# Shared expert of a cross-attention and mixture-of-experts kernel: three blocks of down products moved behind the last routed tile

### What is the reference?

```python
def _mlp(x, w_fc, w_proj):
    return jnp.square(jax.nn.relu(x @ w_fc.T)) @ w_proj.T          # 128 -> 512 -> 128
...
probs = jax.nn.softmax(flat @ router_w.T, axis=-1)
topk_p, topk_i = jax.lax.top_k(probs, TOP_K)
...
for e in range(E):
    out = out + _mlp(flat, w_fc[e], w_proj[e]) * combine[:, e:e + 1]
out = out + _mlp(flat, shared_fc, shared_proj)
x = x + out
```

### What does the change do?

The first half's hidden blocks get a buffer of their own (`hid_first`). Only block 0's down products stay ahead of the first tile; blocks 1 to 3 come behind the second half's up products at the end. The transposes of the first group of rows, and ScalarE's read of them, move ahead. On VectorE the square of the first tile moves ahead of `weigh(1)`. The second half's down products go by query tile, each in a bank of its own, and are added tile by tile. SyncE's store of the first three tiles also waits for the first half's base sum.

```diff
+        hid_first = sb("hid_first", [P, FT, S], F32)
...
+        def downs(i):
+
+            return i + 1
+
+        def hid_of(u):
+
+            return hid_first[:, u, :] if u < FT else hid[:, u % HSLOTS, :]
...
+        SHARED_BANK = (5, 5, 5, 5, 6, 7, 3, 4)
+
+        def shared_ps(t):
+
+            at = t * P if t < TB else 0
+            return ps[:, SHARED_BANK[t], at:at + P]
...
             sp.wait_ge(total_done, 1)
+            sp.wait_ge(base_done, 1)
             sp.dma_start(out_v[:, 0, 0:early, :], x2[:, 0:early, :]).then_inc(out_done, 16)
             load_y(sp, 1, 0)
...
+            read_group(0)
+            gap_exps(1)
             copy_rows(NT - 2)
             copy_rows(NT - 1)
-            gap_exps(1)
-            read_group(0)
...
             assign()
+            square(block_of(0))
             weigh(1)
-            square(block_of(0))
             square(block_of(1))
-            add_shared(0, TB, 1)
             square(block_of(2))
             nets(1)
             for u in range(block_of(3), LAST_BLOCKS + FT):
                 square(u)
                 if u == block_of(FIRST_ADDED):
-                    add_terms(0, 0, SETS[0][1], 1)
+                    add_terms(0, 0, SETS[0][1])
+            add_shared(0, TB, NTILE + 1)
+            dve.wait_ge(base_done, 1)
+            for t in range(TB - 1):
+                add_shared(TB + t, TB + t + 1, NTILE + 2 + t)
             half = TB + TB // 2
-            add_shared(TB, half, NTILE + 2)
-            add_shared(half, NT, NTILE + 3)
-            add_terms(1, SETS[0][1], half, 2)
-            add_terms(1, half, NT, 3)
+            dve.wait_ge(base_done, TB)
+            add_terms(1, SETS[0][1], half)
+            add_shared(NT - 1, NT, NTILE + 1 + TB)
+            dve.wait_ge(base_done, 1 + TB)
+            add_terms(1, half, NT)
...
             def down_shared1():
 
-                pe.wait_ge(base_done, 1)
                 pe.wait_ge(xgt_read, NG)
-                for f in range(FT):
-                    pe.wait_ge(square_done, LAST_BLOCKS + f + 1)
-                    for t in range(TB):
...
+                pe.wait_ge(y_read, NTILE)
+                pe.wait_ge(square_done, LAST_BLOCKS + FT)
+                for t in range(TB):
+                    for f in range(FT):
+                        ins = pe.matmul(shared_ps(TB + t), lhsT=hid_of(LAST_BLOCKS + f)[:, t * P:(t + 1) * P],
+                                        rhs=w[:, 0, FF + f * P:FF + (f + 1) * P], start=(f == 0), stop=(f == FT - 1))
+                    ins.then_inc(down_done, 1)
...
             logits(NT - 1)
+            transpose_group(0)
             down_shared(0, 1)
             ranks(1)
-            down_shared(1, 2)
-            transpose_group(0)
-            down_shared(2, FT)
             up(0)
             up(1)
...
             down(NTILE - 1)
             up_shared(1, 0, FT)
+            down_shared(1, FT)
             down_shared1()
```

More of the change, by code:

```diff
@@ L306, in norm_ps @@
             return ps[:, 3, 0:P] if q == NT - 2 else ps[:, MISC_BANK, 0:P]
-        def shared_ps(b, t):
-            return ps[:, 5 if b == 0 or t < TB // 2 else 6, t * P:(t + 1) * P]
+        SHARED_BANK = (5, 5, 5, 5, 6, 7, 3, 4)
+        def shared_ps(t):
+            at = t * P if t < TB else 0
+            return ps[:, SHARED_BANK[t], at:at + P]
         def rows_of(a):
@@ L367, in _ @@
                         used = NE + before_x if before_x < EXTRA[0] else TILE0[1] + NE + before_x - EXTRA[0]
-                        sp.wait_ge(down_done, downs(block_of(used)))
+                        sp.wait_ge(down_done, downs(used))
                     if n_th >= 2:
@@ L651, in weigh @@
             def weigh(i):
-                act.wait_ge(down_done, downs(block_of(i)))
+                act.wait_ge(down_done, downs(i))
                 if i == YSLOTS:
@@ L906, in square @@
                 dve.wait_ge(relu_done, u + 1)
-                if u >= HSLOTS:
-                    dve.wait_ge(down_done, downs(u - HSLOTS))
-                dve.tensor_tensor(hid[:, u % HSLOTS, :], r[:, u % RSLOTS, :], r[:, u % RSLOTS, :], ALU.mult)\
+                if u >= HSLOTS + FT:
+                    dve.wait_ge(down_done, downs(u - HSLOTS - FT))
+                dve.tensor_tensor(hid_of(u), r[:, u % RSLOTS, :], r[:, u % RSLOTS, :], ALU.mult)\
                     .then_inc(square_done, 1)
             def add_shared(first, last, done):
-                b = first // TB
                 dve.wait_ge(down_done, done)
-                bank = ps[:, 5 if b == 0 or first % TB < TB // 2 else 6, :].rearrange("p (t d) -> p t d", d=D)
-                dve.tensor_tensor(x2[:, first:last, :], bank[:, first % TB:first % TB + last - first, :],
-                                  x2[:, first:last, :], ALU.add).then_inc(base_done, 1)
+                bank = ps[:, SHARED_BANK[first], 0:(last - first) * D].rearrange("p (t d) -> p t d", d=D)
+                dve.tensor_tensor(x2[:, first:last, :], bank, x2[:, first:last, :], ALU.add).then_inc(base_done, 1)
             residual(NT - 2)
@@ L932, in _, with add_terms @@
             square(3)
-            def add_terms(b, first, last, base):
+            def add_terms(b, first, last):
                 dve.wait_ge(y_in_done[b], 16 * TOPK * (1 + b))
-                dve.wait_ge(base_done, base)
                 at = SETS[b][0]
@@ L1181, in down_shared @@
                     for t in range(TB):
-                        ins = pe.matmul(shared_ps(0, t), lhsT=hid[:, f % HSLOTS, t * P:(t + 1) * P],
+                        ins = pe.matmul(shared_ps(t), lhsT=hid_first[:, f, t * P:(t + 1) * P],
                                         rhs=w[:, 0, FF + f * P:FF + (f + 1) * P], start=(f == 0 and t == 0),
@@ L1238, in down @@
                 for f in range(FT):
-                    last = pe.matmul(ps[:, Y_BANK[i % 2], 0:D], lhsT=hid[:, u % HSLOTS, f * P:(f + 1) * P],
+                    last = pe.matmul(ps[:, Y_BANK[i % 2], 0:D], lhsT=hid_of(u)[:, f * P:(f + 1) * P],
                                      rhs=wt[:, FF + f * P:FF + (f + 1) * P], start=(f == 0), stop=(f == FT - 1))
```

### Where does the old version spend its time?

How to read it: one execution, slowest core, us unless ns; L and a number is a source line. 1 busy time by engine, 2 the same in 40 slices (tenths; PEclk the granted TensorE clock), 3 DMA queues, 4 the chain that set the end, 5 groups by cost and what they waited for, 6 DMA issues and landing times.

```text
span 142.8 us, 3075 instructions
## 1 busy us (share of the span) xinstructions
PE 129.8 (91%) x1042; PEld 111.1 (78%) x1042; DVE 83.0 (58%) x218; ACT 74.6 (52%) x154; POOL 76.0 (53%) x125
## 2 busy tenths in 40 slices
PE   6996798988988798998999999999999999999930
PEld 2543577786876778764899999999999999996730
DVE  0659998697888879267658344332333333632633
ACT  3116647495764658536436565555555565554400
POOL 4285695020211566784017877877787885556200
PEclk9999999999999999999999999999999999999996
DMA  3845596459740001016847811794868505600242
GB/s 108 223 160 172 155 279 187 150 138 264 215 140 13 0 5 38 19 57 169 249 172 223 266 64 38 206 330 185 282 201 250 218 28 178 221 20 5 7 177 92
DMA packets 15246, 21.08 MB, mean 148 GB/s; under 512 B 1890, under 2 KB 11238, under 8 KB 15232
## 3 DMA queue, kind: packets, MB, share of 16 engines
q1 hardware_dynamic: 13184, 18.28, 43.4%
q0 software_dynamic: 1472, 2.14, 4.4%
q10 hardware_dynamic: 576, 0.47, 1.0%
HBM read 16.20 MB, written 5.60 MB: 153 GB/s over the span
## 4 chain that ended last, share of the span: by engine, by line
PE 74%; DVE 6%; issue 5%; DMA 4%; POOL 4%; ACT 4%; POOLq 0%; ACTq 0%; DVEq 0%
PE ps L1226 19%; PE ps L1239 19%; PE ps L1077 9%; PE ps L973 5%; PE ps L1061 5%; PE ps L1049 4%; PE ps L1043 3%; ACT p_area L574 3%; DMA g_area<-y_dram 3%; PE ps L1182 3%; PE ps L1211 2%; POOL slots_dram L529 2%; DVE s_max L751 2%; DVE p_area L759 2%; DMA y_dram<-x_area,g_area 2%
## 5 line engine op out<-in xcount | busy, mean ns | idle before, releaser
L909 DVE TENSOR_TENSOR hid<-n_area 128x512 f32<-128x512 f32 x38 | 26.4, 695 | 35.4 <-ACT n_area L640 35.3
L543 POOL DMA_INDIRECT y_dram<-x_area,g_area x30 | 32.9, 1097 | 12.6 <-ACT x_area L656 6.7
L640 ACT ACTIVATE n_area<-ps 128x512 f32<-128x512 f32 x38 | 22.6, 596 | 18.8 <-PE ps L1226 17.0
L529 POOL DMA_INDIRECT slots_dram<-rows,slot x16 | 16.6, 1035 | 12.7 <-DVE rows L825 7.3
L1077 PE MATMUL ps<-v_area,p_area 128*128 128x72 f32 x160 | 19.0, 273 | 0.0
L1077 PEld LDWEIGHTS ps<-v_area,p_area 128*128 128x128 f32 x160 | 18.6, 192 | 0.0
L1239 PE MATMUL ps<-w,hid 128*128 128x128 f32 x128 | 16.9, 275 | 0.0
L1226 PE MATMUL ps<-v_area,w 128*128 128x128 f32 x128 | 16.7, 276 | 0.0
L656 ACT ACTIVATE x_area<-ps,g_area 128x128 f32<-128x128 f32 x30 | 11.0, 367 | 8.9 <-PE ps L1239 8.9
L1239 PEld LDWEIGHTS ps<-w,hid 128*128 128x128 f32 x128 | 15.6, 192 | 0.0
L1226 PEld LDWEIGHTS ps<-v_area,w 128*128 128x128 f32 x128 | 15.4, 192 | 0.0
(11 more groups left out here) (149 smaller groups left out, 174.7 us busy)
## 6 DMA issues: line engine op xcount, KB each, us to landing
p_area<-w_all SPq DMA_DIRECT2D x14, 512.0 KB, 4.7
w<-w_all SPq DMA_DIRECT2D x9, 512.0 KB, 3.7
g_area<-slots_dram SPq DMA_DIRECT2D x7, 264.0 KB, 3.6
slots_dram<-empty SPq DMA_DIRECT2D x1, 1122.0 KB, 8.9
slots_dram<-empty SPq DMA_DIRECT2D x1, 858.0 KB, 8.6
x_area<-x SPq DMA_DIRECT2D x2, 256.0 KB, 3.4
y_dram<-x_area,g_area POOLq DMA_INDIRECT x30
g_area<-y_dram SPq DMA_DIRECT2D x2, 192.0 KB, 4.6
```

The lines of the kernel that those rows point to most:

```text
L529: pool.indirect_dma_start(out=slots_dram, out_offset=bass.IndirectOffsetOnAxis(ap=slot[:, k, q:q + 1], axis=0), in_=rows[:, q, k, :], in_o ...
L543: pool.indirect_dma_start(out=y_dram, out_offset=bass.IndirectOffsetOnAxis(ap=xg[:, i, ID:ID + 1].bitcast(U32), axis=0), in_=y_sb[:, i % Y ...
L640: act.activation(r[:, u % RSLOTS, :], ps[:, UP_BANK[u % UPBANKS], :], ACT.Relu).then_inc(relu_done, 1)
L909: dve.tensor_tensor(hid[:, u % HSLOTS, :], r[:, u % RSLOTS, :], r[:, u % RSLOTS, :], ALU.mult)\
```

### How long did it take before?

| What | Number |
|---|---|
| median of three runs (lowest to highest) | 144.1 us (143.99 to 144.22) |
| profiled execution, own time | 144.8 us |
| its span in the trace | 142.8 us |
| mean granted TensorE clock, share of full speed | 0.991 |
| TensorE busy (matmul) | 129.8 us, 91% |
| VectorE, ScalarE, GpSimd busy | 83.0, 74.6, 76.0 us |
| squares (L909), 128x512, 38 of them | 695 ns each |
| loads of groups (L355), issue to landing | 3.0 / 3.6 / 5.1 us (least, median, most) |
| chain that ended last | TensorE 74%, VectorE 6%, DMA 4% |

### Faster or slower?

Slower: a run takes 0.62% more time than it did.

The kernel after takes 144.99 us (median of 16 runs, 144.68 to 145.52) against 144.05 us before (16 runs, 143.60 to 144.79): ratio 1.0062, 95% interval 1.0046 to 1.0079. It is 0.94 us slower.

What follows compares the result with a forecast made beforehand. From 73 us to the last tile's down products TensorE was taken to bound the kernel, then SyncE's late load the tail: 144.1 - 1.4 (lead kept) + 2.6 (later load) = 145.3 us, range 144.5 to 146.1.

Steps and rivals of the forecast that it cites:

- Three blocks fewer ahead of the first tile: TensorE's list before the routed tiles: three shared blocks leave, about 2.7 us; about 2.4 us left after waiting for block 0's square.
- The second set's rows take part of it back: Second set's sends and loads start some 0.95 us later, so TensorE waits for its first group; 1.4 us of lead remain.
- The load behind SyncE's wait lands about 2.6 us later: Tail: SyncE loads its last terms only after the base sum and early store, landing 2.4 to 2.8 us later, say 2.6.
- The query-tile order of the second half is hidden under this: Tail: adding the second half's down products by query tile costs nothing beyond the late load of the last terms.
- Nothing else ends late in the tail: Tail: VectorE's last additions wait for SyncE's load, 4.4 us from its issue, and nothing else ends later than they do.

### Why was the prediction right, and where it wasn't?

The main cause of the 0.94 us that the kernel lost is its end, where SyncE's load of the last terms waits for products that were moved behind the last routed tile. The change brings TensorE to the end of the last routed tile 1.75 us sooner, but from there to the end of the span it takes 15.76 us instead of 12.92. VectorE's first addition of the last terms starts 11.35 us behind the last tile instead of 8.81, because SyncE's load of them now waits for the base sum of the first half, which ends behind the three moved blocks: it leaves 7.48 us behind the last tile instead of 4.42, and the addition follows 0.52 us faster (3.87 against 4.39 us). Another 0.30 us is the addition of the last query tile, which now stands between the two additions of terms. The sum is -1.75 + 2.54 + 0.30 = +1.09 us in the traces; the medians of the runs differ by 0.94 us.

Step by step:

- **Three blocks fewer ahead of the first tile, 2.4 us left after the wait for the first square.** Right: at the first down product the lead is 2.51 us, and TensorE waited 0.19 us for that square.
- **The second set's rows take part of it back, 1.4 us of lead remain.** The mechanism was right and the size off. Counted from the logits, the sends started 0.68 us later and the loads behind them 0.59 us, instead of 0.95 both; the first group landed in 3.43 us, and TensorE waited 0.49 us for it; 1.75 us of lead remained. This term was mis-sized by 0.35 us.
- **The load behind SyncE's wait lands about 2.6 us later.** Right: 2.54 us, made of 3.06 us later and 0.52 us faster.
- **The query-tile order of the second half is hidden under this.** Wrong by 0.30 us: VectorE takes its list in order, and the last tile's addition stood behind the terms that had come late.
- **Nothing else ends late in the tail.** The sum put the whole 2.6 us on the wait. It sets the end, but two other gates stood behind it that the sum didn't have. In the profiled execution the last scatter of results started 3.85 us behind the last tile instead of 2.12, so the terms could not have been loaded before 6.1 us behind it. And the moved products lengthen TensorE's own list: with the load put ahead of the wait, two of three traces ended through them, and the first addition of the terms started 9.32 us behind the last tile, still 0.51 us later than before the change. So that kernel took 144.35 us, and not the 142.5 that are left if 2.5 us for the wait come off.

What made the scatters late was VectorE's square. A scatter that starts within a square runs up to 1.48 us instead of 0.98, and then ends 0.85 or 0.86 us behind the square's end. With TensorE up to 2.5 us ahead and the sends of the second set not sooner, GpSimd began with more results waiting, and met squares more often: 12 of the 30 scatters took over 1.3 us instead of 5. That the one follows from the other was not tried by itself, and with the load ahead of the wait the three traces have 9, 11 and 7. With a square that takes one of its factors from PSUM, all of them but one took about 1.0 us, and with the wait kept too the last one started 2.12 us behind the last tile again. The Trainium skill's page "SBUF — State Buffer" says in the section "Who interferes with whom" that a VectorE instruction with two SBUF inputs contends with a GpSimd instruction that reads SBUF; the trace agrees, with 1.48 us against 0.98.

The wait and the scatters hide each other. Against the 144.99 us of the change, taking the wait from the load gave 0.64 us (144.35), freeing the scatters with the wait kept gave 1.34 (143.65), and both together 2.72 (142.27). Of what this square gives, 0.53 us is to be had without the change: the kernel before with the same square took 143.49 us. Against that, the change with this square gains 1.2 us if the load goes ahead of the wait, and nothing if the wait is kept.

The two sizes that were off, 0.35 us too little lead and 0.30 us too little tail, went against each other. That the total came so near (145.3 predicted, 144.99 measured) is in part luck.

### What carries over to other kernels?

When an engine is given a lead, ask whether the helper that carries its results away can hold it: here GpSimd's scatters began with a backlog, and the last of them started 3.85 us behind the last tile instead of 2.12. Work that moves from ahead of a loop to behind it is still work: here, even where nothing else was late, the last additions started 0.51 us later behind the loop than before. A wait put into a queue's list holds back everything behind it in that list, so a load that doesn't need the condition goes ahead of it. Where two gates stand close together, one taken away alone looks like a small cause (0.64 us for the wait here, 2.72 us for both), so try each alone and both together before judging.

### What did the runs show of the hardware?

- VectorE's square with two SBUF inputs stretched GpSimd's indirect scatters from 0.98 to up to 1.48 us, and a 128x1 operation of GpSimd from 0.55 to 0.92 us. The same square with one factor from PSUM took 691 ns instead of 697 and stretched neither. In the kernel before this alone gave 0.53 us.
- Where both start within 0.05 us, either can be the one that takes longer: the send 1.48 us and the square 0.69, or the send 0.96 us and the square 0.77, at the same moment of two executions of one kernel.
- With equal periods the meeting repeats: a stretched scatter and its gap last 1.78 us, as a routed tile does, so some stay with the squares for two or three tiles. Which ones do differs from execution to execution. The kernel with the load first spread over 143.4 to 145.2 us, and its three traces fit this as the reason: the stretch behind the last tile took 15.18 us where the last scatter started 3.85 us behind it, and 13.8 us where it started 2.56 us behind it.
- SyncE's load of the terms took 3.30 us of the chain where ScalarE's had left 1.3 us ahead of it, and 2.45 us where that one had left 3.2 us ahead.
